# A 2-layer adapter network in fp32: products of a cleared tile ahead of the first weights, and a second chunk of W1 in plain fp32

**Profiler page.** One profiled execution on the slowest core, in us unless ns is written; L12 is line 12 of the kernel. 1 busy time (PEld: TensorE's weight loads), 2 busy tenths in 40 slices (PEclk: granted clock), 3 DMA queues, 4 the chain that ended last, 5 costly groups with the idle time before them and its releaser, 6 DMA issues.

```text
span 94.3 us, 1676 instructions
## 1 busy us (share of the span) xinstructions
PE 85.3 (90%) x572; PEld 80.8 (86%) x572; DVE 55.0 (58%) x194; ACT 32.8 (35%) x93; POOL 23.1 (24%) x47
## 2 busy tenths in 40 slices
PE   0199999999999999998999999999999999997950
PEld 0175999999999999996899999999999999997830
DVE  0041999142284953148669558669648689642880
ACT  5163978437215721322224140405230414222010
POOL 7993001999550013504000200400200200000000
PEclk9999999999999999999999999999999999999995
DMA  3999999823610089900005603020002020000036
GB/s 32 354 341 356 395 399 345 244 89 88 150 40 0 0 256 230 158 7 7 0 0 116 217 0 112 6 111 0 0 0 111 7 94 17 0 0 3 0 122 211
DMA packets 7018, 10.90 MB, mean 116 GB/s; under 512 B 738, under 2 KB 4322, under 8 KB 7010
## 3 DMA queue, kind: packets, MB, share of 16 engines
q1 hardware_dynamic: 7010, 10.80, 36.7%
HBM read 7.70 MB, written 2.10 MB: 104 GB/s over the span
## 4 chain that ended last, share of the span: by engine, by line
PE 81%; DVE 9%; DMA 4%; issue 1%; ACT 1%; DVEq 0%
PE acc L358 46%; PE layer L439 10%; PE acc L412 5%; PE layer L358 4%; DMA cat_w_n<-in_cat_w_dram 4%; PE bank_x_u L358 3%; PE layer L391 3%; PE layer L350 2%; PE bank_x_u L350 2%; PE layer L449 1%; PE acc L503 1%; DVE gated L846 1%; PE bank_x_u L399 1%; PE bank_gated L350 1%; PE bank_gated L391 1%
## 5 line engine op out<-in xcount | busy, mean ns | idle before, releaser
L358 PE MATMUL acc<-m_b,x_t 128*128 128x408 f32 x84 | 17.9, 356 | 0.0
L358 PEld LDWEIGHTS acc<-m_b,x_t 128*128 128x128 f32 x84 | 15.1, 188 | 0.0
L358 PE MATMUL acc<-cat_w_s 128*128 128x256 f32 (+1 forms) x84 | 14.6, 330 | 0.0
L358 PEld LDWEIGHTS acc<-cat_w_s 128*128 128x128 f32 x84 | 13.3, 201 | 0.6 <-issue 0.6
L358 PE MATMUL acc<-m_a,x_t 128*128 128x256 f32 x84 | 12.3, 285 | 0.0
L358 PEld LDWEIGHTS acc<-m_a,x_t 128*128 128x128 f32 x84 | 11.2, 191 | 0.1
L767 DVE TENSOR_TENSOR cat_w_s<-cat_w_n,cat_w_s 128x512 fp32r<-128x512 f32 (+3 forms) x8 | 5.8, 761 | 8.2 <-ACT cat_w_s L635 8.0
L439 PE MATMUL layer<-m,x_t 128*128 128x168 f32 x64 | 10.3, 306 | 0.0
L305 POOL CAST m_b<-lora_g 128x64 fp32r<-128x64 f32 x8 | 1.9, 236 | 30.9 <-PE acc L358 30.9
L439 PEld LDWEIGHTS layer<-m,x_t 128*128 128x128 f32 x64 | 9.4, 189 | 0.0
L412 PE MATMUL acc<-cat_w_n 128*128 128x256 f32 (+1 forms) x8 | 4.7, 768 | 4.3 <-DMA cat_w_n<-in_cat_w_dram 4.3
(11 more groups left out here) (101 smaller groups left out, 144.4 us busy)
## 6 DMA issues: line engine op xcount, KB each, us to landing
x_t<-in_x_turned_dram SPq DMA_DIRECT2D x4, 512.0 KB, 4.0
cat_w_n<-in_cat_w_dram SPq DMA_DIRECT2D x4, 452.0 KB, 5.2
out_dram<-y SPq DMA_DIRECT2D x7, 256.0 KB, 2.0
w_cat_n<-in_w_cat_dram SPq DMA_DIRECT2D x4, 340.5 KB, 8.2
g_stack<-g SPq DMA_DIRECT2D x3, 196.0 KB, 4.6
cat_w_n<-in_cat_w_dram SPq DMA_DIRECT2D x1, 512.0 KB, 9.5
lora_a_g<-in_lora_a_dram SPq DMA_DIRECT2D x8, 64.0 KB, 2.1
exp_b_n<-in_exp_b_dram SPq DMA_DIRECT2D x1, 512.0 KB, 8.5
```

The source lines that it names most:

```text
L358: last = pe.matmul(dst, left[a], right[b], start=start and n == 0, stop=stop and n == 2, skip_group_check=True)
```

**Old kernel.**

| | us |
|---|---|
| median of 3 runs | 95.81 (95.46 to 95.97) |
| profiled execution, own time | 96.31 |
| its span | 94.3 |
| TensorE busy (matmul) | 85.3 (90%) |
| VectorE busy | 55.0 (58%) |
| ScalarE busy | 32.8 (35%) |
| GpSimd busy | 23.1 (24%) |
| mean granted TensorE clock | 0.988 |

**Computes.**

```python
def cond(x, W, bias, A, B, idx, s):          # layer 0: top-1 routing, layer 1: top-2 with softmax
    return x @ W + bias + s * (x @ A[idx]) @ B
def ffn(x, Wr, A, Bw):                       # layer 1 adds x @ W_base.T + b_base
    gate = routed(x @ Wr.T)
    return (gate[..., None] * (x @ A)) @ Bw
x = x + ffn0(cond0(x))
x = x + ffn1(cond1(x))                       # (8, 128, 512)
```

**Change tried.** Eight products of a 128x128 tile of zeros stand ahead of TensorE's program, and go to a bank that is overwritten later; VectorE clears the tile first. Chunk 2 of M1's first two blocks is multiplied in plain fp32, as chunk 0 is. The splits of chunk 0 and 2 are still needed for later products (blocks 2 and 3, and G1); the split of chunk 2 moves behind two W0 packs on ScalarE, and behind the last W0 pack and the first sums on VectorE, and chunk 0's low part moves between chunks 1 and 3. The rest of W1 is split in two pieces of 128 columns by 4 chunks each, the first of which is all that block 2 waits for.

```diff
@@ -67,6 +67,7 @@
 
 
         ident = sb("ident", [P, P])
+        nought = sb("nought", [P, P])
         diag = sb("diag", [P, NCAT + KC - 1])
         expert_no = sb("expert_no", [P, E])
 
@@ -147,6 +148,7 @@
             return acc_of(t)[:, at:at + 2 * w].rearrange("p (a b) -> p a b", a=2)[:, :, 0:HB]
 
 
+        nought_ready = sem("nought_ready")
         labels_in, exp_b_in, b_base_in, lora1_gathered, w1_rest_in = (
             sem(n) for n in ("labels_in", "exp_b_in", "b_base_in", "lora1_gathered", "w1_rest_in"))
         x_loaded = [sem(f"x_loaded_{i}") for i in range(2)]
@@ -182,9 +184,15 @@
         BANK_OF = (5, 7, 4, 6, 1, 3, 4, 0, 5, 4, 5, 6, 7)
         NOT_ON_DVE = (F_M0, F_M0_LAST, F_G0)
         M1_LOW_AT = ((3, 1), (4, 2), (5, 6), (7, 8))
-        W1_LOW_ALL = 2 * KC
+
+        EXACT = (0, 2)
+        W1_HIGH = {1: (3, 2), 3: (5, 4), 0: 1, 2: 6}
+        W1_LOW = {1: (2, 1), 3: (5, 4), 0: 3, 2: 6}
+        W1_REST = 7
 
         FIRST = 2
+
+        WARM = 8
 
         Z_G0, Z_U0, Z_U1, Z_G1_STACK = 1, 2, 3, 4
 
@@ -402,18 +410,18 @@
 
             def multiply_first_w1(k):
 
-                if k == 0:
-
-
-                    pe.wait_ge(cat1_w1_in[0], 16)
+                if k in EXACT:
+
+
+                    pe.wait_ge(cat1_w1_in[k], 16)
                     for n, (a, b) in reversed(tuple(enumerate(BLOCKS))):
                         for c in range(FIRST):
                             at = NCAT + c * P
-                            pe.matmul(banks[BANK_OF[F_M1[c][n]]][:, 0:b - a], cat1_w1_n[:, 0, at:at + P],
-                                      cat1_w1_n[:, 0, a:b], start=True, stop=False, skip_group_check=True)
+                            pe.matmul(banks[BANK_OF[F_M1[c][n]]][:, 0:b - a], cat1_w1_n[:, k, at:at + P],
+                                      cat1_w1_n[:, k, a:b], start=k == 0, stop=False, skip_group_check=True)
                     return
-                for piece, n in enumerate((1, 0)):
-                    pe.wait_ge(cat1_w1_low, 2 * (k - 1) + piece + 1)
+                for n in (1, 0):
+                    pe.wait_ge(cat1_w1_low, W1_LOW[k][n])
                     for c in range(FIRST):
                         multiply_w1(c, n, range(k, k + 1))
 
@@ -528,11 +536,15 @@
                          ).then_inc(y_filled, 1)
 
 
+            pe.wait_ge(nought_ready, 1)
+            for _ in range(WARM):
+                pe.matmul(banks[BANK_OF[F_G0]][:, 0:P], nought[:, :], nought[:, :], start=True, stop=True,
+                          skip_group_check=True)
             for k in range(KC):
                 multiply_first_w1(k)
             for k in range(KC):
                 multiply_w0(k)
-            pe.wait_ge(cat1_w1_low, W1_LOW_ALL)
+            pe.wait_ge(cat1_w1_low, W1_REST)
             multiply_w1(2, 0)
             pe.wait_ge(m0_copied, 1)
             score0(0, 0)
@@ -551,6 +563,7 @@
             multiply_lora_b1(1)
             pe.wait_ge(exp_b0_low, 1)
             ffn0(0)
+            pe.wait_ge(cat1_w1_low, W1_REST + 1)
             multiply_w1(3, 0)
 
             pe.wait_ge(*low_of(F_G1 + 1))
@@ -687,13 +700,17 @@
                      w0_cat0_n[:, k, 0:D].rearrange("p (d c) -> p c d", c=KC)[:, 0:KC // 2, :]).then_inc(w0_low_packed, 1)
 
             high_first(0, 0, NFIRST)
-            for k in range(1, KC):
+            for k in (1, 3):
                 high_first(k, NB, NFIRST)
                 high_first(k, 0, NB)
-            for k in range(KC):
-                pack_w0(k)
+            pack_w0(0)
+            pack_w0(1)
+            high_first(2, 0, NFIRST)
+            pack_w0(2)
+            pack_w0(3)
             act.wait_ge(w1_rest_in, 16)
-            copy(cat1_w1_s[HIGH][:, :, NFIRST:NW], cat1_w1_n[:, :, NFIRST:NW]).then_inc(cat1_w1_high, 1)
+            for a in range(NFIRST, NW, P):
+                copy(cat1_w1_s[HIGH][:, :, a:a + P], cat1_w1_n[:, :, a:a + P]).then_inc(cat1_w1_high, 1)
             high_m1(0, 1)
             high_m1(1, 1)
             high_m1(0, 0)
@@ -775,7 +792,7 @@
                 dve.wait_ge(dve_step, steps[0])
 
             def low_w1(n, chunks, a, b):
-                dve.wait_ge(cat1_w1_high, n + 1)
+                dve.wait_ge(cat1_w1_high, n)
                 low(cat1_w1_s[LOW][:, chunks, a:b], cat1_w1_n[:, chunks, a:b], cat1_w1_s[HIGH][:, chunks, a:b]
                     ).then_inc(cat1_w1_low, 1)
 
@@ -876,19 +893,26 @@
                                 w0_cat0_n[:, k, 0:D].rearrange("p (d c) -> p c d", c=KC)[:, KC // 2:KC, :]
                                 ).then_inc(w0_high_packed, 1)
 
-            for k in range(1, KC):
-                low_w1(2 * k - 1, k, NB, NFIRST)
-                low_w1(2 * k, k, 0, NB)
+            dve.memset(nought[:, :], 0.0).then_inc(nought_ready, 1)
+            def low_first(k):
+                low_w1(W1_HIGH[k][1], k, NB, NFIRST)
+                low_w1(W1_HIGH[k][0], k, 0, NB)
+
+            low_first(1)
+            low_w1(W1_HIGH[0], 0, 0, NFIRST)
+            low_first(3)
             pack_w0(0)
-            low_w1(0, 0, 0, NFIRST)
-            for k in range(1, KC):
-                pack_w0(k)
+            pack_w0(1)
+            pack_w0(2)
             dve.wait_ge(const_step, 6)
             sum_m1(0, 1)
             sum_m1(1, 1)
+            pack_w0(3)
+            low_w1(W1_HIGH[2], 2, 0, NFIRST)
             sum_m1(0, 0)
             sum_m1(1, 0)
-            low_w1(2 * KC - 1, slice(0, KC), NFIRST, NW)
+            for n, a in enumerate(range(NFIRST, NW, P)):
+                low_w1(W1_REST + n, slice(0, KC), a, a + P)
             dve.wait_ge(*high_of(F_M0_LAST))
             dve.tensor_copy(m0[1][:, :, 0:SIDE], m0[0][:, :, 0:SIDE]).then_inc(m0_copied, 1)
             sum_m1(2, 0)
```

**Effect.** New time over old: 0.9849, so faster.

The kernel after took 94.41 us in the median of 5 runs (94.31 to 94.53), against 95.90 us (95.46 to 96.00) for the kernel before, run beside it: a ratio of 0.9849, 95% interval 0.9828 to 0.9870. That is 1.49 us faster; 94.0 us had been forecast.

What follows compares the result with a forecast made beforehand. TensorE was taken to bound the start; with chunks ending at 13.2 us instead of 14.94, first scores start at about 19.0 instead of 20.78. That gives 95.8 - 1.8 = 94.0 us, range 93.1 to 95.4.

Steps and rivals of the forecast that it cites:

- The half speed: Chunk 0 at TensorE's start: runs at the 1.2 GHz level, 3.6 ns a column; zero products cut 4.69 us to 2.9.
- The strongest way to the other side: Zero products fail to speed TensorE; chunk 0 stays 4.7 us, ending at 96.3 us; chance 0.09 of slower by over 0.5%.
- the 0.4 to 0.5 us: Extra cost of multiplying chunk 2 in plain fp32, counted in the slower case that ends at 96.3 us.
- The plain chunk 2: Chunk 2 on TensorE: 2.2 us in plain fp32 against 1.8 us split, so it adds 0.4 us.
- The sum: TensorE's start: 4.5 + 2.9 + 1.8 + 2.2 + 1.8 = 13.2 us for chunks, W0 near 16.9, scores about 19.0.
- The last term: After the first scores: work depends on TensorE's results and LoRA gathers have slack, so the 1.8 us gain reaches the end.
- what limits a faster start: Before block 2: VectorE readies W1's rest at about 16.7 us, so a still faster start gains at most 0.2 us.
- The size: Whole kernel: gain of 1.8 us, from 95.8 to 94.0 us; chance 0.84 of faster by over 0.5%.

**Why the prediction was right.**

The kernel got 1.5 us faster (95.90 to 94.41 us) because TensorE no longer begins its real work at half speed, and for no other reason that the runs show. With the eight products of zeros alone, put into the kernel before, it took 94.43 and 94.47 us in two sets of runs. With all of the change but these products it took 96.25 us, a ratio to the kernel before of 1.003 (0.999 to 1.008).

**The half speed.** The prediction read from durations, not from the granted clock, that chunk 0 ran at the 1.2 GHz level: 3.6 ns a column there and 1.7 ns in the later W0 products, both plain fp32. This held. The engine had been idle for 4.3 us before; with the products of zeros from 1.06 to 4.84 us, chunk 0 took 2.47 us instead of 4.69. The prediction had 2.9 us. The Trainium skill, in "TensorE: Matmul & The Clock Gate", Part 1, states that the array's clock is passed at half rate by default and that sustained activity lifts this; the traces agree (3.6 against 1.7 ns). The same part warns that trace events of the clock gate can't be fully trusted, and here too the trace agrees: the granted clock reads 1.00 in every microsecond of the slow stretch. Busy DMA queues were not the cause: their share was 0.97 beside the slow chunk 0 and 1.02 beside the fast one (6 to 7 us).

**The strongest way to the other side** was that products of zeros don't lift the clock, with 96.3 us. They do. Without them the rest of the change took 96.25 us, near that price, but this doesn't confirm the 0.4 to 0.5 us that it was made of: the ratio to before reaches from 0.999 to 1.008, and in the profiles chunks 1 to 3 took 6.12 us against 5.91, so 0.2 us more. Four products of zeros instead of eight, which end at 3.1 us and leave TensorE idle for 1.14 us, were as good as none: chunk 0 took 4.69 us and the kernel 95.86 us. The prediction had not asked how much of the idle time has to be filled.

**The plain chunk 2.** The prediction charged it 0.4 us and no gain. The chain shows 2.18 us for it and 1.78 us for the split chunk 3. Over chunks 1 to 3, the kernel after takes 6.01 us in each of two profiles, and the kernel before with the zeros alone 5.60 and 5.38; like for like, with a wait for VectorE ahead of chunk 1 in both, it is 6.01 against 5.60. The wait that the plain chunk takes away, for ScalarE and VectorE to split chunk 2, was at most 0.3 us even with the faster start. Side by side, the zeros alone took 94.47 us and the whole change 94.73 us, with ratios to before of 0.986 (0.981 to 0.990) and 0.989 (0.985 to 0.994): whether the rest of the change costs a little or nothing stays open; no gain of it was seen.

**The sum.** Predicted and measured in the kernel after: W0's products start at 13.2 and 13.32 us, block 2 at 16.9 and 17.02, the first scores at 19.0 and 19.16. That these agree so well is in part luck, as three terms were off and nearly cancelled. Chunk 0 began at 4.84 us and not at 4.5, because the products of zeros outlast the landing (ScalarE took chunk 0 up at 4.17 us); it took 2.47 us and not 2.9; and chunk 1 took 2.04 us and not 1.8, because its first weights waited 0.6 us for VectorE's low part. Against before, chunk 0 gave back 2.22 us (4.69 to 2.47), its later start took 0.51 and chunks 1 to 3 another 0.10, which leaves the 1.62 us by which the first scores came sooner. The last term, that all of this reaches the end, held: from the first scores to the end of the span it is 73.3 to 73.5 us in all seven profiles, with first scores anywhere from 18.91 to 21.08 us.

**What missed** besides these sizes was what limits a faster start. The prediction said that VectorE would finish the first piece of the rest of W1 at about 16.7 us, so that a still faster start would gain no more than 0.2 us (its own terms, 13.2 + 0.4 for a pack + 1.1 + 1.1 + 0.6, come to 16.4). Both pieces, 1.28 us together, began at 15.23 us, so the first was done about 15.9 us, over a microsecond before block 2 began at 17.02. VectorE had begun its last W0 pack at 12.97 us, before the 13.2 us that the prediction took for the landing, and each step after it came sooner. The split in two pieces was not needed either: in the kernel before with the zeros alone, the one piece (1.23 us) began at 15.37 us in one profile, and block 2 followed at 17.01 without a wait. What holds TensorE up first is chunk 1, which has to land and be split. In the two profiles of the kernel before with the zeros alone, chunk 0 was done at 6.87 and at 7.92 us, 1.05 us apart, but W0's products began at 13.06 and 13.30, only 0.24 us apart: in the first TensorE waited 0.59 us for chunk 1's low part.

**The size** was 1.49 us by the medians for a forecast of 1.8. The forecast was taken from a profiled execution of 96.31 us, slower than each of the five runs behind the median of 95.90, and set against a median. Whether that execution was slower at its start isn't shown. The profiles alone differ by 1.8 us in span (94.3 to 92.5), of which 1.62 us stand at the first scores and 0.2 us come after them, where the prediction had no term. The runs of the kernel before spread from 94.83 to 96.51 us on one chip, and no trace shows what the shorter ones do differently; that the moment at which the clock rises differs between them is a guess.

**What to carry to other kernels.**

Work out TensorE's cost per column from durations at the kernel's start and later, whatever the granted clock says; where it is twice as high at first and the engine waits for its first data, fill the whole wait with products of a cleared tile, up to the landing: half the filling, which ended 1.1 us early, gained nothing. The full filling paid although it ended some 0.6 us after the landing; nothing between the two was measured. Look next at the second piece of data, as its landing and split are what a faster start runs into. Then try each other part of a change alone: here one of four parts brought all of the gain, and a plain fp32 product that spares a wait of at most 0.3 us for a split costs 0.4 us itself. A forecast from a trace is for that execution; see first where its own time stands among the runs.

**What the runs showed of the hardware beyond this.**

- The same eight products of zeros didn't give chunk 0 the same time: 2.35, 2.67, 2.72 and 3.29 us by the timelines of four executions (they count some overlap with the products ahead, so 2.67 is the chain's 2.47). "TensorE: Matmul & The Clock Gate" in the Trainium skill, Part 1, states that the moment at which the clock rises varies from run to run, as it doesn't depend on the kernel's start; the four durations agree with that, though no run here shows the moment itself.
- The landing of chunk 1 varied far more than that of chunk 0. Chunk 0 let ScalarE begin at 4.04 to 4.31 us in all seven profiles; ScalarE began on chunk 1 at 5.39 to 6.34 us in six of them and at 7.70 us in the seventh, with the same transfers issued. This is the timeline of ScalarE in the kernel after without the zeros:

```profile
4.13 0.96 ACT L648 ACTIVATE cat_w_s<-cat_w_n 128x904 fp32r<-128x904 f32 x1 [2.10 <-DMA cat_w_n<-in_cat_w_dram]
7.70 1.05 ACT L648 ACTIVATE cat_w_s<-cat_w_n 128x512 fp32r<-128x512 f32 x2 [2.61 <-DMA cat_w_n<-in_cat_w_dram]
```

Behind a slow chunk 0 that cost TensorE 0.21 us. Behind a fast one it would be a longer wait; no profile here shows the two together. The waits seen for chunk 1 in kernels with eight products of zeros were 0.59 and 0.39 us, in two of four profiles.
